# Self-attention with projections and output rows inside its rounds, and a four-column mean in the first mixture

### What does this kernel compute?

```python
def attn(x):                       # x: layernorm(x), [4, 128, 512], 16 heads of 32
    q, k, v = split(x @ w_qkv.T + b_qkv)
    q, k = rope(q), rope(k)
    scores = where(causal, q @ k.T / sqrt(32), min)
    ex = exp(scores - max(scores))
    o = (ex / (sum(ex) + 1e-8)) @ v
    return o @ w_out.T + b_out

def ffn0(x, E=16, F=128):          # x: layernorm(x)
    masked = softmax(x @ wg + bg) * top2_mask
    route = masked / (masked.sum(batch) + 1e-6) * B
    # every expert takes the 64 tokens of a sequence with the largest route
    h = gelu(x[chosen] @ w1[e] + b1[e])
    z = x + scatter_add(h @ w2[e] + b2[e])
    return (z - mean(z)) / sqrt(var(z) + 1e-5) * gamma + beta

def mix(x, ctx):                   # W = [W1, W2]
    return x @ W1.T + (sum(ctx, rows) @ W2.T / 2048) + b

x = x + cross_attn(ln(x), ctx)
x = x + attn(ln(x))
x = x + ffn0(ln(x))
x = x + mix(ln(x), ctx)
x = x + gated_linear_attention(ln(x))
x = x + ffn1(ln(x))                # 15 experts and a shared one
```

### What was edited?

Self-attention: keys are copied as turned (`kT`, one ScalarE copy in place of four into a zeroed block), and the scores are 16 matmuls of 32 rows and 128 columns, two row tiles into two banks; the heads of `s2` are in the order of their row tile. The last tile's query and key projections follow the first scores, and its value projection stands in round 0. Maxima, exponentials and inverse sums go by halves. Output rows of tile t-1, their addition and statistics stand in round t.

First experts: GpSimd's addition of beta moves into the loop over experts, VectorE takes over `x0_lo`, and the b2 rows move from before the loop into experts 1 to 3. The first down matmuls stand ahead of the selection's turn. The mean's row is made with the four mean columns as weights, so that it has four rows, and it is added in the mixture by a matmul with a column of the identity, in place of a GpSimd addition; fillers (`keep_busy`) are cut from 14 to 10 before the mixture and by 6 in the selection.

```diff
-QKV_BANK = (0, 1, 4, 5)
+QKV_BANK = (0, 1, 4, 5, 0, 1, 4, 5, 0, 1, 0, 1)
...
-        kblk = [kb(128, KC, 512), kb(104, KC, 512)]
-        s2 = [kb(8 + 8 * i, KC, 512) for i in range(2)]
-        pT2 = kb(0, KC, 512)
+        kT = kb(128, KC, T)
+        s2 = [kb(8 + 8 * i, HPC, KC * S) for i in range(2)]
+        pT2 = kb(0, HPC, KC * S)
...
-        mixrow = kb(144, B, D)
+        mixrow = kb(144, D)
...
+        def added0(e, t):
+            return B * e + t + 1 + 2 * ((e >= 2) + (e >= 3))
...
-            pool.wait_ge(parts_ready, H * B)
-            nc.gpsimd.memset(kblk[1], 0.0).then_inc(pool_zeroed, 1)
             pool.wait_ge(wo_ready, B)
-            nc.gpsimd.memset(kblk[0], 0.0).then_inc(pool_zeroed, 1)
+            nc.gpsimd.memset(b2blk[0:B * E0], 0.0).then_inc(pool_zeroed, 1)
...
-            pool.wait_ge(qkv_ready, 3 * B)
-            nc.gpsimd.memset(b2blk[0:B * E0], 0.0).then_inc(pool_zeroed, 1)
             for t in range(B):
 
                 heads = s2[t % 2].rearrange("p m (j k) -> p (m j) k", k=S)
-                pool.wait_ge(s2_inverse, t + 1)
                 for h in (0, HH):
+                    pool.wait_ge(s2_inverse, 2 * t + h // HH + 1)
                     nc.gpsimd.tensor_tensor(heads[:, h:h + HH, :], heads[:, h:h + HH, :],
                                             asum[:, t, h:h + HH].unsqueeze(2).to_broadcast([P, HH, S]), ALU.mult)\
                         .then_inc(s2_norm, 1)
...
-            pool.wait_ge(affine_loaded, 16 * B + 32)
-            pool.wait_ge(xn_ready, 3 * B)
-            for t in range(B):
-                nc.gpsimd.tensor_tensor(x[:, t, :], x[:, t, :], beta, ALU.add).then_inc(beta_added, 1)
...
-            rest_x(0, x0_hi, x0_lo)
...
-                if e == 1:
-                    pool.wait_ge(mixrow_ready, B)
-                    for t in range(B):
-                        nc.gpsimd.tensor_tensor(mixrow[:, t, :], mixrow[:, t, :], b_mix, ALU.add)\
-                            .then_inc(mixrow_ready, 1)
+                if 2 <= e < 2 + B:
+                    if e == 2:
+                        pool.wait_ge(affine_loaded, 16 * B + 32)
+                        pool.wait_ge(xn_ready, 3 * B)
+                    nc.gpsimd.tensor_tensor(x[:, e - 2, :], x[:, e - 2, :], beta, ALU.add).then_inc(beta_added, 1)
...
-            pool.wait_ge(mixrow_ready, 2 * B)
-            pool.wait_ge(xn_ready, 4 * B)
-            for t in range(B):
-                nc.gpsimd.tensor_tensor(x[:, t, :], x[:, t, :], mixrow[:, t, :], ALU.add).then_inc(x_biased, 1)
...
-            def kblk_copy(t):
+
+            def kT_copy(t):
 
                 act.wait_ge(kT_psum, t + 1)
-                for j in range(HPC):
-                    src = ps[DH * j:DH * j + DH, 3, :].rearrange("p (m s) -> p m s", s=S)
-                    nc.scalar.activation(kblk[t % 2][DH * j:DH * j + DH, :, S * j:S * j + S], src, ACT.Copy)\
-                        .then_inc(kblk_ready, 1)
-
-            def exp_tile(t):
-                for h in range(H):
-                    if h % HH == 0:
-
-                        act.wait_ge(s2_max, 2 * t + h // HH + 1)
-                    part = s2[t % 2][:, h // HPC, S * (h % HPC):S * (h % HPC) + S]
+                nc.scalar.activation(kT[:, :, S * t:S * t + S], ps[:, 3, :].rearrange("p (m s) -> p m s", s=S), ACT.Copy)\
+                    .then_inc(kT_ready, 1)
+
+            def exp_half(t, half):
+                act.wait_ge(s2_max, 2 * t + half + 1)
+                for h in range(HH * half, HH * half + HH):
+                    part = s2[t % 2][:, h // KC, S * (h % KC):S * (h % KC) + S]
                     nc.scalar.activation(part, part, ACT.Exp, bias=amax[:, t, h:h + 1], scale=SCALE,
                                          accum_out=asum[:, t, h:h + 1]).then_inc(s2_exp, 1)
 
-            kblk_copy(0)
-            kblk_copy(1)
+            kT_copy(0)
+            kT_copy(1)
             for t in range(B):
-                exp_tile(t)
-                if t + 2 < B:
-                    kblk_copy(t + 2)
+                exp_half(t, 0)
+                if t < 2:
+                    kT_copy(t + 2)
+                exp_half(t, 1)
...
-                if e == 1:
-                    for t in range(B):
-                        act.wait_ge(mean_mixed, t + 1)
-                        nc.scalar.activation(mixrow[:, t, :], ps[:, 4 + t, :], ACT.Copy).then_inc(mixrow_ready, 1)
...
+            def rope(t):
...
+            def inverse_sums(t, half):
+
+                dve.wait_ge(s2_exp, H * t + HH * (half + 1))
+                sums = asum[:, t, HH * half:HH * half + HH]
+                link(nc.vector.tensor_scalar(sums, sums, 1e-8, None, ALU.add))
+                nc.vector.reciprocal(sums, sums).then_inc(s2_inverse, 1)
+
+            def pT2_copy(t, j):
+                dve.wait_ge(p2_transposed, HPC * t + j + 1)
+                nc.vector.tensor_copy(pT2[:, j, :], ps[:, 4 + j % 2, :]).then_inc(pT2_ready, 1)
+
+            def oT_copy(t):
                 dve.wait_ge(o2_ready, t + 1)
                 nc.vector.tensor_copy(oT[:, :, S * t:S * t + S], ps[:, t % 2, :].rearrange("p (m s) -> p m s", s=S))\
                     .then_inc(o2_evac, 1)
 
-
-            for t in range(B):
-                qkv_rows(t)
+            def add_out(t):
+                dve.wait_ge(out2_ready, t + 1)
+                nc.vector.tensor_tensor(x[:, t, :], x[:, t, :], ps[:, 2 + t % 2, :], ALU.add).then_inc(x_added, 1)
+                if t >= 1:
+                    dve.wait_ge(x_added, B + t)
+                    spread(2, t - 1, x)
+
+            for t in range(B - 1):
+                for n in range(3):
+                    qkv_row(3 * t + n)
+                rope(t)
                 if t >= 1:
                     qT_copy(t - 1)
-                if t == 2:
-                    self_scores(0)
-            for t in range(1, B + 1):
-                inverse_sums(t - 1)
-                if t < B:
-                    self_scores(t)
-                self_weigh(t - 1)
-
-            nc.vector.tensor_scalar(ctxmean[:, :], ctxmean[:, :], 1.0 / L, None, ALU.mult).then_inc(mean_ready, 1)
-            add_rows(2, out2_ready, 2, 2, B, 2 * B)
+            self_scores(0)
+            qkv_row(3 * B - 3)
+            qkv_row(3 * B - 2)
+            rope(B - 1)
+            qT_copy(B - 2)
+            for t in range(B):
+                inverse_sums(t, 0)
+                if t + 1 < B:
+                    self_scores(t + 1)
+                inverse_sums(t, 1)
+                pT2_copy(t, 0)
+                pT2_copy(t, 1)
+                if t == 0:
+                    qkv_row(3 * B - 1)
+                pT2_copy(t, 2)
+                pT2_copy(t, 3)
+                if t == 0:
+                    qT_copy(B - 1)
+                    nc.vector.tensor_scalar(ctxmean[:, :], ctxmean[:, :], 1.0 / L, None, ALU.mult).then_inc(mean_ready, 1)
+                    dve.wait_ge(x_biased, 2 * B)
+                else:
+                    add_out(t - 1)
+                oT_copy(t)
+            add_out(B - 1)
+            dve.wait_ge(x_added, 2 * B)
+            spread(2, B - 1, x)
...
+            for k in range(0, KC, 2):
+                dve.wait_ge(x_hi_ready, k // 2 + 1)
+                nc.vector.tensor_tensor(x0_lo[:, k:k + 2, :], xnT[:, k:k + 2, :], x0_hi[:, k:k + 2, :].bitcast(F32), ALU.subtract)\
+                    .then_inc(x_split, 1)
...
+            dve.wait_ge(late_loaded, N_LATE)
+            dve.wait_ge(mean_mixed, 1)
+            nc.vector.tensor_tensor(mixrow[0:B, :], ps[0:B, 7, :], b_mix[0:B, :], ALU.add).then_inc(mixrow_ready, 1)
...
+                for t in (2 * e - 4, 2 * e - 3) if e in (2, 3) else ():
+                    dve.wait_ge(b2_ready, t + 1)
+                    dve.wait_ge(y0_added, added0(e - 1, t))
+                    nc.vector.tensor_tensor(xn[:, t, :], xn[:, t, :], ps[:, 2 + t % 2, :], ALU.add).then_inc(y0_added, 1)
...
-                keep_busy((0, 3, 3, 14, 3, 3)[stage], 0)
+                keep_busy((0, 3, 3, 10, 3, 3)[stage], 0)
...
-                pe.wait_ge(kblk_ready, HPC * (t + 1))
+                pe.wait_ge(kT_ready, t + 1)
+                for pair in (0, 2):
+                    if t > 0 or pair > 0:
+                        pe.wait_ge(s2_masked, HPC * t + pair)
+                    for m in range(KC):
+                        for j in (pair, pair + 1):
+                            rows = slice(DH * j, DH * j + DH)
+                            ins = mm(ps[:, 6 + j % 2, S * m:S * m + S], qT[rows, m, S * t:S * t + S],
+                                     kT[rows, m, S * t:S * t + S], 0, 1)
+                            if m == KC - 1:
+                                ins.then_inc(s2_ready, 1)
+
+            def turn_p(t, j):
+                pe.wait_ge(s2_norm, 2 * t + j // 2 + 1)
+                if HPC * t + j >= 2:
+                    pe.wait_ge(pT2_ready, HPC * t + j - 1)
                 for m in range(KC):
-                    if KC * t + m >= 2:
```

(153 more changed lines are left out.)

15 lines of the change are left out of this document (3 added, 12 removed).

### What did one profiled run look like?

The page is one execution under the profiler, slowest core; times in us unless marked ns, Lnnn a source line. Parts: engine busy times, 40 slices in busy tenths (PEclk is TensorE's granted clock), DMA queues, the critical chain, the costliest instruction groups (busy, mean ns, idle before and its releaser), DMA issues.

```text
span 1437.2 us, 22771 instructions
## 1 busy us (share of the span) xinstructions
PE 1348.7 (94%) x8820; PEld 998.1 (69%) x8820; DVE 732.3 (51%) x1037; ACT 638.3 (44%) x1112; POOL 419.9 (29%) x298
## 2 busy tenths in 40 slices
PE   8999999999999999999986799998989999999995
PEld 5876678767786678766444458843558789999994
DVE  5327822485326833386457535467443125665564
ACT  3226832286225842187046224412134345666663
POOL 3220012100220012010233436620027954554454
PEclk9999999999999999999998899999999999999999
DMA  6300051003300040031013201120200469999992
GB/s 241 143 1 2 15 191 48 1 2 119 134 0 1 2 166 1 8 148 35 19 40 141 117 1 60 59 117 0 99 19 1 178 233 340 348 368 357 346 353 61
DMA packets 38927, 162.12 MB, mean 113 GB/s; under 512 B 12912, under 2 KB 21232, under 8 KB 27712
## 3 DMA queue, kind: packets, MB, share of 16 engines
q1 hardware_dynamic: 32096, 153.36, 28.1%
q0 software_dynamic: 4016, 7.45, 2.1%
q10 hardware_dynamic: 2736, 0.16, 0.1%
HBM read 149.29 MB, written 17.40 MB: 116 GB/s over the span
## 4 chain that ended last, share of the span: by engine, by line
PE 57%; issue 21%; POOL 11%; DVE 7%; ACT 3%; POOLq 0%; ACTq 0%; DVEq 0%
PE ps L1532 35%; PE ps L1497 16%; POOL dU_lo L712 6%; PE ps L1583 5%; ACT arena L804 1%; POOL out L728 1%; POOL slot_rows L704 1%; POOL d_lo L682 1%; POOL u_lo L676 1%; DVE arena L1387 1%; DVE stats L1061 1%; POOL x_lo L620 1%; PE ps L1511 1%; ACT arena L809 1%; DVE amax L1243 1%
## 5 line engine op out<-in xcount | busy, mean ns | idle before, releaser
L1497 PE MATMUL ps<-arena 128*32 128x128 f32 (+3 forms) x4104 | 341.9, 331 | 13.1 <-DVE arena L1234 4.1
L1497 PEld LDWEIGHTS ps<-arena 128*32 128x32 f32 (+2 forms) x4104 | 243.6, 147 | 98.3 <-issue 75.5
L1474 DVE TENSOR_TENSOR dU_lo<-arena,dU_hi 128x1024 fp32r<-128x1024 f32 x38 | 124.6, 3280 | 94.1 <-ACT dU_hi L1006 94.1
L569 POOL TENSOR_TENSOR c_lo<-arena,c_hi 128x2048 fp32r<-128x2048 f32 x9 | 41.4, 4597 | 405.3 <-ACT c_hi L782 390.5
L1141 DVE CUSTOM_DVE_ANT_0 arena<-ps,mask 128x2048 f32<-128x2048 f32 x64 | 146.3, 2286 | 24.8 <-issue 24.8
L809 ACT ACTIVATE arena<-arena,negm 128x2048 f32<-128x2048 f32 x64 | 128.1, 2002 | 31.8 <-DVE negm L1145 31.8
L1583 PE MATMUL ps<-ident,arena 128*128 128x128 f32 x1024 | 132.2, 279 | 7.6 <-DVE arena L1123 3.1
L1123 DVE COPY arena<-ps 128x512 f32<-128x512 f32 x64 | 44.2, 691 | 178.9 <-PE ps L1532 178.9
L1583 PEld LDWEIGHTS ps<-ident,arena 128*128 128x128 f32 x1024 | 109.3, 140 | 31.7 <-issue 11.6
L804 ACT ACTIVATE arena<-ps 128x512 f32<-128x512 f32 x160 | 91.2, 590 | 48.7 <-PE ps L1583 48.4
L1532 PE MATMUL ps<-wv_hi,c_hi 128*128 128x512 f32 x256 | 102.3, 400 | 4.7 <-issue 4.7
(11 more groups left out here) (276 smaller groups left out, 2269.8 us busy)
## 6 DMA issues: line engine op xcount, KB each, us to landing
arena<-in_m SPq DMA_DIRECT2D x42, 2048.0 KB, 9.8
arena<-in_ctx SPq DMA_DIRECT2D x9, 1024.0 KB, 4.9
arena<-in_w SPq DMA_DIRECT2D x8, 1024.0 KB, 6.8
slot_rows<-in_m SPq DMA_DIRECT2D x12, 660.0 KB, 6.0
xn<-in_ctx SPq DMA_DIRECT2D x7, 1024.0 KB, 5.0
arena<-slot_rows SPq DMA_DIRECT2D x20, 264.0 KB, 12.7
arena<-in_mask SPq DMA_DIRECT2D x4, 1024.0 KB, 8.8
arena<-in_wqkv SPq DMA_DIRECT2D x1, 3072.0 KB, 16.2
```

What stands on the lines that cost most here:

```text
L1474: nc.vector.tensor_tensor(dU_lo[:, 2 * q:2 * q + 2, :], m2[s][:, 2 * q:2 * q + 2, :], dU_hi[:, 2 * q:2 * q + 2, :].bitcast(F32), ALU.subtr ...
L1497: return nc.tensor.matmul(out, lhsT, rhs, start=(k == 0), stop=(k == n - 1))
```

### How long did it take before?

| | before |
|---|---|
| median of 3 runs | 1440.89 us (1440.72 to 1441.24) |
| the profiled execution, time | 1438.96 us |
| its span | 1437.2 us |
| PE busy | 1348.7 us (94%) |
| DVE busy | 732.3 us (51%) |
| ACT busy | 638.3 us (44%) |
| POOL busy | 419.9 us (29%) |
| granted TensorE clock, mean | 0.983 |

### What did the forecast say?

One long chain passing between engines was taken as the bound, with no engine full where the change acts. From 1440.9 us, 8 us for self-attention and 19 us for the first experts came off: 1414 us, range 1407 to 1423.

### Did it help?

Change in run time: -1.5%.

The kernel takes 1419.86 us (1418.93 to 1420.47), against 1441.07 us for the kernel before in the same comparison: the ratio is 0.9849, with a 95% interval of 0.9832 to 0.9866. That is 21.2 us less by the medians; the two profiled executions differ by 19.0 us of span.

The account below looks back on a forecast made before the run.

Parts of the forecast that it names:

- 8 us from self-attention: Self-attention: net saving of about 8 us from an earlier start and fewer output rows at the end, less exposed GpSimd work.
- 19 us from the experts: First experts: net saving of about 19 us from earlier up matmuls, a shorter mean and a filled wait.
- GpSimd's work away from in front of the up matmuls: First experts: beta adds move into the loop and VectorE does x_lo, so TensorE starts about 4.5 us earlier.
- shortened the mean: First experts: the mean over broadcast columns shrinks from 13.73 us to a quarter, 3.4 us; 10.3 us less.
- the wait for the choice of tokens: First experts: first down and third up matmuls fill this 6.6 us wait, leaving some 2.5 us; 4 us less.
- One projection was to leave the time ahead of the rounds: Self-attention: one last-tile projection moves behind the turned weights, so the rounds start about 4 us earlier.
- One tile's output rows were to leave 3.4 us at the end: Self-attention's end: output rows move into the rounds, leaving one tile's 3.4 us instead of three; 6.9 us less.
- The exposed half of GpSimd's multiplication: Self-attention rounds: GpSimd's half of its 3.75 us is exposed, costing about 0.5 us a round, 2 us in the last.
- the 12.30 us called three projections: Before the self-attention rounds: the last tile's three projections were said to keep TensorE at 737.37 to 749.69.
- the 11.59 us called three tiles' output rows: After the last self-attention round: three tiles' output rows were said to take 11.59 us.
- Adding the mean's row by a matmul: First mixture: the mean's row was to cost what the four removed fillers did.
- The forecast's danger, the lower clock for six experts: First six experts: TensorE's matmul passes take 0.43 us, not 0.23, adding 30 us, ending at 1444 us; slower given 0.02.

### Why was the prediction right in the sum and wrong in two of its stages?

**The total.** 1414 us was forecast, with a range of 1407 to 1423, and 1419.86 us was measured: faster, as said, by 21 us in place of 27. The main cause is the context mean of the first experts, made with four weight columns: 10.2 us less on the chain of waits. The forecast of 8 us from self-attention and 19 us from the experts became a loss of 1.3 and a gain of 17.0 us in the profiled execution, with 3.2 to 4.9 us lost in the mixture and 7.4 us gained in the gated attention, which the forecast left out. That the total fell into the range is in part luck: with the gated attention's wait put back alone the kernel took 1425.1 us, which is outside it.

**The first experts: right, and the main cause of the gain.** The forecast took GpSimd's work away from in front of the up matmuls, shortened the mean, and filled the wait for the choice of tokens. The stretch shrank from 126.6 to 109.6 us (to 111.1 us in other executions of the same code). The largest part is the context mean with four weight columns in place of sixteen broadcast matmuls: 3.54 us where there were 13.73. With these matmuls made four times over, and nothing else changed, the kernel took 1428.3 us in place of 1419.9, and 9.6 us came back between the first up matmul and the first chosen addition. The move of beta and of x_lo away from GpSimd let TensorE start its up matmuls 8.4 us after the layer norm in place of 13.0, 4.6 us less, as forecast; this part was read from the two traces and not run alone. The wait for the choice of tokens was to give 4 us and gave about 3: from the mean's end to the next expert it was 10.1 us with 3.5 us of bias rows in it, and is now 8.7 us with 5.4 us of expert matmuls in it, while the bias rows in the loop cost 3.8 us (10.1 - (8.7 - 5.4) - 3.8 = 3.0).

**Self-attention: wrong, 8 us forecast, none gained.** The moves were right about the work and left out new waits, the clock behind them, and the collision of VectorE with GpSimd. The rounds started 1.6 us later instead of 4 us earlier, they took 3.9 us longer together, and the end shrank by 4.3 us instead of 6.9: 1.3 us lost. Three steps failed.
- One projection was to leave the time ahead of the rounds, so that they start about 4 us earlier. It left, and VectorE's step behind the projections still stood 48.9 us after the first of them in both kernels. The two row tiles write both score banks at once, so the second pair of heads waits for VectorE: 3.60 us idle where there were 2.00, then 2.07 us for scores that take 1.16, and 9.33 us for two projections that take 6.9 at the full clock. With one of these projections placed between the two pairs the rounds started 6.5 us earlier and the kernel took 1412.7 us. The last tile's rotation behind them then took 4.1 us in place of 2.5, since VectorE and GpSimd now do their parts at the same moment; no run removed this.
- One tile's output rows were to leave 3.4 us at the end. They took 5.4 us, at the lower clock for part of the time, and TensorE stood idle for 0.81 us before them, which rows of two other tiles had filled. In two kernels with the same last round the rows took 3.70 us, so up to 1.7 us of this goes with the execution and not with the change.
- The exposed half of GpSimd's multiplication was to cost about 0.5 us a round and 2 us in the last. The last round grew by 3.6 us, from 8.6 to 12.2. TensorE waits 3.10 us for GpSimd's multiplication by the inverse sums, turns two groups, and only then makes 4.61 us of output rows that the third turn stands behind. With those rows ahead of the turns, in that round alone, the kernel took 1414.2 us, and the last output rows started 4.1 us earlier.

The first round grew by 0.7 us; the two in the middle, 12.6 and 12.0 us against 12.6 and 12.3, cost nothing where 0.5 us each was priced. Two rows were also read too wide, with little harm to the sum: the 12.30 us called three projections hold 10.3 us of them behind four score records, and the 11.59 us called three tiles' output rows begin with 1.1 us of weighing.

**The mixture: wrong by 3.2 to 4.9 us, by execution.** Adding the mean's row by a matmul was to cost what the four removed fillers did. By columns that is so, 3.5 us; but it took 5.81 us, and the ten fillers behind it 11.71 us in place of 8.75, so the transposes started 5 us late instead of with the layer norm. The cause is that these matmuls contract over four rows: with the same rows filled up with zeros to 128, the group ran at the full clock and the kernel took 1415.7 us. With the fillers ahead of them and no idle time, they still took 4.87 us. In the kernel after TensorE was busy for 95% of the 35 us from the experts' last addition at a mean granted clock of 0.85, and with full rows for 94% at 1.00. The Trainium skill, page "TensorE: Matmul & The Clock Gate", section "What's actually happening", says that the clock is set by how busy the engine has been recently; the trace bears this out only in part, since the time occupied was nearly the same in both windows and the granted clock was not.

**The gated linear attention: not priced.** The change holds one more edit, which neither its description nor the excerpt of the diff above shows:

```diff
-            pe.wait_ge(gq_done, GH)
-            project(xnT, lv, 0, gv_ready)
+            project(xnT, lv, 0, gv_ready, gq_done)
```

The new argument lets each tile of the value projection wait for its own gated query in place of all four. TensorE had idled there for 4.04 us and come back slowly, 17.07 us for a projection that now takes 13.90. With the old wait put back alone the kernel took 1425.1 us, 5.2 us more.

**The other side.** The forecast's danger, the lower clock for six experts, did not come: in the kernel after the loop ran at 0.23 us a pass, with a granted clock of 1.00. It came in small in four of the seven profiled executions, where the loop's first 8 us ran at a mean granted clock of 0.79 and the loop took 83.7 us in place of 82.1. Why only in some is not shown.

**Open.** The 1.8 us gained ahead of self-attention and the 1.0 us lost behind the gated attention have no shown cause; the same code reached self-attention at 698.2 to 700.1 us in seven executions. About 1.4 us of the gated attention's gain is not explained by the wait. The first experts' earlier start (4.6 us) and the filled wait for the choice of tokens (3 us) are read from the traces alone.

### What carries over to other kernels?

A wait of 3 to 4 us on TensorE mostly cost twice here, once as idle time and once in the matmuls behind it (1.8 us in the gated attention, over 3 us behind the first scores); so when work is moved, ask which wait it could stand in, and place it there, not behind it. Two row tiles that fill both banks at once take away the overlap that two banks gave. A matmul that is narrowed in its rows can slow itself and its neighbours, where one narrowed in its weight columns did not; zeros up to the full height were cheaper than the saving. Read the whole of a large diff for every changed wait, since a single one was worth 5 us here and a whole rearranged stage nothing. And before a microsecond is put down to a change, look at the same stretch in runs that did not touch it.

### What was not expected of the hardware?

**Four rows and the clock.** Four 512-column f32 matmuls over four rows took 5.81 us in the kernel after (4.09 to 5.24 us in four other executions, and 4.87 us with no idle time ahead), over 128 rows 3.70 us. Over 64 rows, the b2 rows of the kernel before, four such matmuls took 3.66 us. The mean's own matmuls, with 128 rows and four weight columns, took 3.54 us for eight records, at the full clock, and 13.90 us when made four times over.

**VectorE and GpSimd side by side.** The last tile's rotation now runs on both at the same moment, since it follows the key projection and not the value projection. Timeline of the kernel after, the two engines:

```profile
748.64 0.69 DVE L1201 TENSOR_TENSOR arena<-arena,cossin 128x512 f32<-128x512 f32 x1
748.75 1.73 POOL L594 TENSOR_TENSOR arena<-arena,cossin 128x512 f32<-128x512 f32 x1 [16.06 <-DVE arena L1193]
749.25 1.78 DVE L1202 TENSOR_TENSOR arena<-arena,cossin 128x512 f32<-128x512 f32 x1
750.44 1.73 POOL L595 TENSOR_TENSOR arena<-arena,cossin 128x512 f32<-128x512 f32 x1
751.06 1.67 DVE L1204 TENSOR_TENSOR arena<-arena 128x512 f32<-128x512 f32 x1
```

A tile earlier, where they did not meet, the second and third VectorE steps took 0.68 and 0.69 us and GpSimd's steps 1.27 to 1.30 us; the first VectorE step, which met GpSimd's last one there, took 1.62 us in place of 0.69. Here two instructions with two SBUF inputs each slow each other, and the three VectorE steps took 4.1 us in place of 3.0 a tile earlier. The Trainium skill, page "GPSIMD Engine Reference", section "8. Key points", says that GpSimd shares its SBUF interfaces with VectorE, with contention where a VectorE instruction has two SBUF inputs; the trace agrees, with 1.78 against 0.68 us. ScalarE's exponentials ran in the same moment, and no run here took them away, so their share is not shown.

**Row tiles.** Eight score matmuls of 32 rows and 128 columns took 1.16 us. By an estimate from the turns, where four 128-column records took 0.44 us, their sixteen records would take 1.8 us one after the other. The Trainium skill, page "TensorE: Matmul & The Clock Gate", section "Part 3: Packing small matmuls — row/col tiling", says that small matmuls on different tiles of the array run at the same time; the trace agrees as far as this goes.
